# Summing the nine taps of image 0: three on TensorE, six on GpSimd, and the first two blocks of image 1 in the usual manner

## The chip, the cores and the metric

The kernel runs on one core of one Trainium2 chip. The metric is the device time of one launch in microseconds. Three runs of the kernel before took 2083.8, 2087.3 and 2087.73 us; their median is 2087.3 us.

## The reference

The input is 16 images of 256 channels and 56 x 56 pixels in fp32. Two residual layers follow each other, each with a group norm (32 groups) ahead of it:

```
def _L0_conv_ref(x, w1, gamma, beta, mean, var, w2, b2):      # 16 groups of 16 channels, 3x3 taps
    t = einsum('bchw,oc->bohw', x, w1)                        # 64 hidden units
    t = relu(t * scale + (beta - mean * scale))               # scale = gamma / sqrt(var + eps)
    weight = einsum('bchw,oc->bohw', t, w2) + b2              # one 3x3 kernel per pixel and group
    out = (weight * patches(pad(x))).sum(taps)
def _L1_conv_ref(x, weights):                                 # 256 -> 256 channels, 3x3, pad 1
    bin_w = mean(|w|, per output channel) * sign(w)
    return conv(x, bin_w)
x = x + _L0_conv_ref(_gn(x), ...)
x = x + _L1_conv_ref(_gn(x), weights)
```

## The kernel before, in words

An image is cut into seven blocks (NB) of eight rows. A block has 2 x 456 columns on 128 partitions: two halves of the channels, rows of 57 columns with the border. The blocks are counted through, so block g = 7 is the first of image 1. Layer 0 makes a block in these steps. ScalarE normalises the input (`normalise`). TensorE computes the hidden units (`hidden`), and ScalarE and VectorE make them T (`hidden`, `low_activations`). TensorE computes the per-pixel kernels in three tiles of three taps (`weight_tile`), and ScalarE and VectorE split each tile into a high and a low half (`high`, `low_rows`). TensorE spreads a tile's three taps over the channels into three PSUM banks (`broadcast`, L967, called the selection below); VectorE multiplies them with the shifted input (`products`, three calls per block called row 0, 1 and 2, and `last_product` for tap 8). The three banks serve all three rows, so the selection of a row waits until VectorE has used the row before (`prod_done`).

The products of taps 0 to 7 stand in the eight slots of PROD, of which there is one set; tap 8 of an early block stands in LAST. They have to be summed. In the usual manner GpSimd makes seven adds per block (L436). For the first blocks, called early (`early`, g < EARLY, which is 9 here), TensorE sums five taps by matmuls with the identity matrix (`add_products`, L1015): two matmuls for each tap, each recorded as two instructions. ScalarE then moves the sum from PSUM into X1 (`early_sum`, L552, recorded at L557), and GpSimd adds the taps 5, 6, 7 and 8 to it (`sum_block_early`, L391, recorded at L398).

Each engine works through its own list in the order in which the code calls, and waits on semaphores. Around the change these matter. VectorE may write a slot of PROD only when the block before has been summed out of it (`slots_free`, L691):

```
if row < 2:
    dve.wait_ge(tensor_added, ...)      # the last of this row's taps that TensorE sums
if row > 0:
    dve.wait_ge(added, (g - 1) * SUMS + max(POOL_TAPS.index(k) + 1 for k in taps if k in POOL_TAPS))
```

GpSimd starts on an early block when its early sum is there (`last_ready`), and VectorE's `last_product` of an early block waits until GpSimd has finished the block before. In one early block TensorE's list is: selection 0, hidden units of the next block, tile 2, selection 1, tile 0 of the next block, the matmuls of taps 0 and 1, selection 2, tile 1 of the next block, the matmuls of taps 2, 3 and 4. ScalarE has, beside its part of the chain, side work in image 0: the signs and magnitudes of the convolution's weights (`signs`, whose magnitudes GpSimd sums in `sum_abs`, L401), the statistics of image 1's input (`x_piece`), and those of the block before that GpSimd has finished (`x1_piece`, which waits for `added`).

The convolution of layer 1 (`convolve`, L986) lags: image 0's first block is convolved in the step of block 9, once the group statistics of image 0 are known. These need the last block of image 0 (`x1_piece(0, 0, 6)`, `channel_stats`, `group_average`, `group_variance`, `root`, `scale_and_bias`). From there TensorE has 72 convolution matmuls in every block, and GpSimd sums in the usual manner. The last image's convolution is done in another form at the end, which the change does not touch.

Of the kernel before, what the change touches and what calls it, by code (L numbers as in the profile page):

```python
# [71 lines left out]
def program(nc, x, w1t, bn, w2t, b2_rows, conv_w, tap_sel, group_avg, identity, half_scale, low_mask, out):  # L72
# [23 lines left out]
    with ExitStack() as ctx:  # L96
# [105 lines left out]
        TENSOR_TAPS = (0, 1, 2, 3, 4)  # L202
        POOL_TAPS = (5, 6, 7, 8)
        EARLY = NB + CONV_LAG
# [252 lines left out]
        def _(act):  # L457
# [94 lines left out]
            def early_sum(g, parity, j):  # L552

                if (g, j) == (NB, 0):
                    act.wait_ge(abs_summed, 1)
                act.wait_ge(tensor_added, (g + 1) * len(TENSOR_TAPS))
                act.activation(X1[:, parity, :, wide_of(j)], EARLY_SUM, ACT.Identity, bias=BACK[:, parity, 1:2], scale=1.0  # L557
                               ).then_inc(last_ready, 1)
# [22 lines left out]

            def step(im):
                for j in range(NB):
                    nxt = next_block(im, j)
# [8 lines left out]
                    if j == 0 and im.before:  # L593
                        x1_piece(im.n - 1, 1 - im.parity, NB - 1)
                    if norm_block(im, j):
                        normalise(*norm_block(im, j))
                    if nxt:
                        high(g, 0, buf)
                    if im.before and j == 1:
                        split(im.n - 1, 1 - im.parity, 0, 1)  # L600
                        split(im.n - 1, 1 - im.parity, 1, 0)
# [15 lines left out]
                    if im.here and early(im.n * NB + j):  # L617
                        early_sum(im.n * NB + j, im.parity, j)
                    if isinstance(im.n, int) and im.n == 0 and j < SIGN_PARTS:
                        signs(j)  # L620
# [30 lines left out]
        def _(dve):  # L651
# [39 lines left out]
            def slots_free(g, row):  # L691

                taps = range(TPT * row, min(TPT * row + TPT, SUMS))
                if early(g) or (isinstance(g, int) and g == EARLY):
                    if g > 0:
                        if row < 2:
                            dve.wait_ge(tensor_added, (g - 1) * len(TENSOR_TAPS)
                                        + max(TENSOR_TAPS.index(k) + 1 for k in taps if k in TENSOR_TAPS))
                        if row > 0:
                            dve.wait_ge(added, (g - 1) * SUMS + max(POOL_TAPS.index(k) + 1 for k in taps if k in POOL_TAPS))  # L700
                elif later(g - 1):
                    dve.wait_ge(added, (g - 1) * SUMS + TPT * row + len(taps))
# [121 lines left out]
            def step(im):  # L824
                n, parity = im.n, im.parity
                for j in range(NB):
# [30 lines left out]
                    if j == 0 and im.before:  # L857
                        channel_stats(1, n - 1)
# [7 lines left out]
                    if im.here:  # L866
                        last_product(g, j)
                        if not early(g):
                            final_term(g, parity, PROD[:, SUMS - 1, :, :], LAST_TAP)
                    if nxt:  # L870
                        low_rows(next_g, 1, buf)
# [71 lines left out]
        def _(pe):  # L943
# [82 lines left out]
            def keep_clock(count):  # L1026

                for _ in range(count):
                    pe.matmul(PS[:, BCAST, 0:BLK], X[:, 0, 0, 0:P], X[:, 0, 0, 0:BLK], start=True, stop=True)

            pe.wait_ge(first_loaded[0], 16)
            keep_clock(6)
            pe.wait_ge(consts_loaded, 16 * CONSTS)
            group_average(0, 0)
            keep_clock(4)
# [5 lines left out]

            def step(im):
                n, parity = im.n, im.parity
                for j in range(NB):
                    nxt, c = next_block(im, j), conv_block(im, j)
# [25 lines left out]
                    if im.here and early(g):  # L1071
                        add_products(g, 0, 1)
# [10 lines left out]
                    if j == 0 and im.before:  # L1083
# [5 lines left out]
                    if im.here and early(g):  # L1089
                        add_products(g, 2, 3, 4)  # L1090
                    if c:
                        convolve(c[0], c[2], 58, 72)
                    if isinstance(n, int) and (n, j) == (0, NB - 1):
                        sum_weights()
# [76 lines left out]
```

## Time and profile before

| quantity | value |
|---|---|
| median of three runs | 2087.3 us |
| the profiled execution, its own time | 2088.59 us |
| its span | 2086.8 us |
| mean granted TensorE clock | 0.98 |
| PE / DVE / ACT / POOL busy | 96% / 87% / 60% / 80% |
| chain that ended last: PE / ACT / DVE / issue | 72% / 7% / 7% / 6% |

Beside the span the profiled execution holds 1.8 us. PE is TensorE's matmuls, PEld its weight loads, DVE is VectorE, ACT is ScalarE, POOL is GpSimd. Busy shares are over the whole span; the first 200 us differ from the rest, so they are read by stretches of time and by the timeline. In the timeline a row gives the start, the duration (of the first to the last where several are merged), the instruction, and in brackets how long the engine had been idle before it and what released it. The clock of a stretch is a share of 2.4 GHz.

### The profile page before, as it was taken

Reading aid. Unit: us, or ns where it says so; the run is one execution under the profiler, and the core shown is the slowest. Engines: PE = TensorE matmul, PEld = TensorE weight load, DVE = VectorE, ACT = ScalarE, POOL = GpSimd, SP = SyncE. Lnnn points to the kernel's source line nnn. Section 1 sums busy time; section 2 is a strip of 40 time slices with the busy share of each in tenths; the row PEclk is TensorE's granted clock in tenths of the full one; section 3 lists DMA queues with packets and bytes.
Section 4 is the critical chain, followed back from the end, with each engine's and each line's share of the span. In section 5 each row is a group of like instructions: output and inputs, shape, how many; then the busy total and the mean of one; then the engine's idle time right before and its main releaser. Section 6 shows DMA issues by size and latency. Waiting matters only on the chain.

```text
span 2086.8 us, 32960 instructions
## 1 busy us (share of the span) xinstructions
PE 2002.2 (96%) x10788; PEld 972.7 (47%) x10788; DVE 1809.6 (87%) x2099; ACT 1244.4 (60%) x2122; POOL 1660.3 (80%) x789
## 2 busy tenths in 40 slices
PE   6777999999999999999999999999999999999999
PEld 2333444444444444444444444444444444444455
DVE  6677889899898989989898998989989888999866
ACT  5647566575755757566575655657575665755431
POOL 3565988888888888888888888888888888888861
PEclk8788999999999999999999999999999999999999
DMA  4010200202021020201102020020202002000001
GB/s 177 20 42 0 89 27 27 89 27 90 28 76 40 28 91 27 89 27 51 67 27 89 28 89 29 27 87 30 88 23 91 25 27 89 27 27 27 34 37 54
DMA packets 36161, 108.07 MB, mean 52 GB/s; under 512 B 2960, under 2 KB 30704, under 8 KB 31984
## 3 DMA queue, kind: packets, MB, share of 16 engines
q1 hardware_dynamic: 35952, 105.55, 13.2%
q8 instruction: 98, 1.61, 0.3%
q14 instruction: 111, 0.91, 0.1%
HBM read 54.16 MB, written 51.38 MB: 51 GB/s over the span
## 4 chain that ended last, share of the span: by engine, by line
PE 72%; ACT 7%; DVE 7%; issue 6%; ACTq 0%; DVEq 0%; POOL 0%
PE PS L997 57%; PE PS L963 5%; ACT JUNK_X L465 5%; PE PS L978 4%; PE PS L952 3%; PE PS L1108 3%; DVE HL L762 1%; ACT PS L534 1%; DVE PROD L721 1%; DVE WZ L754 1%; DVE PROD L740 1%; DVE PS L734 1%; ACT HL L540 1%; DVE PROD L723 0%; ACT WH L523 0%
## 5 line engine op out<-in xcount | busy, mean ns | idle before, releaser
L997 PE MATMUL PS<-HL,CW 128*128 128x456 f16 (+1 forms) x7560 | 1552.8, 355 | 15.5 <-DVE HL L762 15.0
L436 POOL TENSOR_TENSOR X<-X,PROD 128x912 f32<-128x912 f32 x618 | 1312.5, 2124 | 89.3 <-POOL X L436 49.1
L997 PEld LDWEIGHTS PS<-HL,CW 128*128 128x128 f16 x7560 | 710.5, 97 | 739.6 <-issue 97.9
L523 ACT ACTIVATE WH<-PS,B,MASK 96x456 f16<-96x456 f32 x336 | 243.9, 726 | 332.8 <-PE PS L963 330.9
L465 ACT ACTIVATE JUNK_X<-X 128x784 f16<-128x784 f32 (+1 forms) x464 | 411.0, 888 | 33.2 <-POOL X L398 22.6
L719 DVE TENSOR_TENSOR PROD<-PS,XN 128x2736 f32<-128x2736 f32 x112 | 336.7, 3006 | 60.1 <-PE PS L978 54.6
L436 POOL TENSOR_TENSOR X<-PROD 128x912 f32<-128x912 f32 x103 | 219.2, 2128 | 177.5 <-DVE PROD L719 177.5
L726 DVE TENSOR_TENSOR PROD<-PS,XN 128x1824 f32<-128x1824 f32 x112 | 230.3, 2056 | 83.9 <-PE PS L978 56.8
L512 ACT ACTIVATE T<-PS,BNF 64x228 f16<-64x228 f32 x224 | 120.3, 537 | 266.1 <-PE PS L952 263.0
L754 DVE SCALAR_TENSOR_TENSOR WZ<-PS,B,WH 96x456 f16<-96x456 f32 x336 | 228.5, 680 | 29.6 <-ACT WH L523 29.3
L721 DVE TENSOR_TENSOR PROD<-PS,XN 128x1824 f32<-128x1824 f32 x112 | 229.6, 2050 | 8.0 <-PE PS L978 5.9
L963 PE MATMUL PS<-T,W 128*96 128x456 f16 x672 | 191.9, 368 | 18.4 <-DVE WZ L754 15.6
L534 ACT ACTIVATE PS<-X,NORM_UP 128x448 f32<-128x448 f32 x210 | 150.8, 718 | 71.9 <-DVE HL L762 53.3
L978 PE MATMUL PS<-WZ,SEL 32*128 32x456 f16 x1008 | 125.1, 364 | 35.4 <-DVE PROD L719 17.2
L762 DVE TENSOR_TENSOR HL<-PS,HL 128x448 f16<-128x448 f32 x210 | 129.8, 618 | 26.9 <-ACT PS L534 26.9
L769 DVE SCALAR_TENSOR_TENSOR X<-PS,CSC,X 128x448 f32<-128x448 f32 x210 | 142.4, 678 | 10.2 <-PE PS L997 6.5
L398 POOL TENSOR_TENSOR X<-X,PROD 128x912 f32<-128x912 f32 x27 | 57.2, 2118 | 97.4 <-ACT X L557 96.0
L723 DVE SCALAR_TENSOR_TENSOR PROD<-PS,BACK,XN 128x912 f32<-128x912 f32 x112 | 129.4, 1156 | 0.0
L502 ACT ACTIVATE XN<-X,NORM_UP 128x896 f32<-128x896 f32 x112 | 125.8, 1124 | 1.5 <-DVE NORM_UP L689 1.5
L740 DVE SCALAR_TENSOR_TENSOR PROD<-PS,BACK,PROD 128x912 f32<-128x912 f32 x103 | 120.3, 1168 | 3.7
L540 ACT ACTIVATE HL<-X,NORM_UP 128x896 f16<-128x896 f32 x105 | 118.2, 1126 | 0.0
L963 PEld LDWEIGHTS PS<-T,W 128*96 128x96 f16 x672 | 79.2, 125 | 78.1 <-DVE T L747 17.2
(79 smaller groups left out, 1098.2 us busy)
## 6 DMA issues: line engine op xcount, KB each, us to landing
out_dram<-X SPq DMA_DIRECT2D x111, 448.0 KB, 2.9
X<-x_dram SPq DMA_DIRECT2D x30, 1568.0 KB, 9.6
X<-x_dram SPq DMA_DIRECT2D x4, 784.0 KB, 6.4
X<-conv_w_dram SPq DMA_DIRECT2D x1, 2304.0 KB, 11.4
out_dram<-X SPq DMA_DIRECT2D x2, 224.0 KB, 1.9
X<-w2t_dram SPq DMA_DIRECT2D x1, 144.0 KB, 7.2
SEL<-sel_dram SPq DMA_DIRECT2D x1, 72.0 KB, 6.6
GAVG<-group_avg_dram SPq DMA_DIRECT2D x1, 64.0 KB, 8.0
```

The source lines that it names most:

```text
L436: pool.tensor_tensor(acc, PROD[:, 0, :, :] if i == 1 else acc, PROD[:, k, :, :], ALU.add).then_inc(added, 2 if i == 1 else 1)
L465: act.activation(junk, src, func, accum_out=PART[:, kind, h, piece:piece + 1]).then_inc(sums_ready[kind], 1)
L523: act.activation(WH[:, buf, :], PS[0:TPT * WROWS, WTILE, 0:WIDE], ACT.Identity, bias=B2[:, 2, i:i + 1], scale=MASK[:, :]).then_inc(high_re ...
L534: act.activation(pixels_of_one(PS[:, UP, 0:WIDE]), pixels_of_one(X1[:, parity, t, wide_of(b)]), ACT.Identity, bias=bias, scale=scale).then ...
L719: dve.tensor_tensor(PROD[:, 0:3, :, :], weights(0, 3), shifted(j, 0, 3), ALU.mult).then_inc(prod_done, 3)
L721: dve.tensor_tensor(PROD[:, 3:6:2, :, :], weights(3, 2, 2), shifted(j, 3, 2, 2), ALU.mult).then_inc(prod_done, 2)
L726: dve.tensor_tensor(PROD[:, 6:8, :, :], weights(6, 2), shifted(j, 6, 2), ALU.mult).then_inc(prod_done, 2)
L754: dve.scalar_tensor_tensor(out=WZ[:, buf, i, :], in0=PS[0:TPT * WROWS, WTILE, 0:WIDE], scalar=B2[:, 1, i:i + 1], in1=WH[:, (buf + i) % 2, ...
L762: dve.tensor_tensor(pixels_of_one(HL[:, 1, t, inner(b)]), pixels_of_one(PS[:, UP, 0:WIDE]), pixels_of_one(HL[:, 0, t, inner(b)]), ALU.subt ...
L963: ins = pe.matmul(PS[0:TPT * WROWS, WTILE, 0:WIDE], W2[:, h, TPT * WROWS * i:TPT * WROWS * (i + 1)], T[:, buf, :], start=h == 0, stop=h == 1)
L978: ins = pe.matmul(PS[:, BCAST + r, 0:WIDE], SEL[rows, r, :], WZ[rows, buf, row, :], start=True, stop=True)
L997: ins = pe.matmul(PS[:, CONV + o, rows], CW[:, t, k, P * o:P * (o + 1)], HL[:, h, t, tap_of(b, k)][:, rows], start=first, stop=last)
```

## The change

The change touches the first nine blocks and a few lines ahead of them.

- TensorE sums the taps 0, 1 and 2 of an early block and GpSimd the taps 3, 5, 4, 6, 7 and 8, in this order. So row 1 and row 2 of VectorE's products wait only for GpSimd's adds of the block before, row 0 only for TensorE's.
- TensorE's matmuls of the three taps stand together behind selection 2 and tile 1 of the next block.
- ScalarE's step in image 0 is written out by itself: the signs come ahead of the next block's high halves, the early sum follows them, and image 1's statistics stand behind the early sum, two pieces in each of four blocks.
- The early blocks end with image 0 (EARLY is 7). The blocks 7 and 8 are summed in the usual manner: tap 8 goes through PSUM and `final_term`, and GpSimd makes seven adds.
- In block 7 ScalarE's sums of block 6 stand behind the normalisation and the first high half, and VectorE's `channel_stats` and TensorE's `group_average` stand later in their lists.
- TensorE's first matmuls, whose results are not used, wait for two loads in turn; those behind the first group average are twelve of 128 columns where there were four of 448.

The diff, cut to its core (the first `early_step` is ScalarE's, the second TensorE's):

```diff
-        TENSOR_TAPS = (0, 1, 2, 3, 4)
-        POOL_TAPS = (5, 6, 7, 8)
-        EARLY = NB + CONV_LAG
+        TENSOR_TAPS = (0, 1, 2)
+        POOL_TAPS = (3, 5, 4, 6, 7, 8)
+        EARLY = NB
...
             def early_sum(g, parity, j):
 
-                if (g, j) == (NB, 0):
-                    act.wait_ge(abs_summed, 1)
...
+            def early_step(im, j):
+
+                n, parity, b = next_block(im, j)
+                g, buf = n * NB + b, (parity + b) % 2
+                hidden(g, buf)
+                high(j, 2, (im.parity + j) % 2)
+                normalise(*norm_block(im, j))
+                if j < SIGN_PARTS:
+                    signs(j)
+                high(g, 0, buf)
+                if j >= 1:
+                    x1_piece(im.n, im.parity, j - 1)
+                if j == 4:
+                    root(0, im.n + 1)
+                high(g, 1, (buf + 1) % 2)
+                early_sum(j, im.parity, j)
+                if j < 4:
+                    for piece in (2 * j, 2 * j + 1):
+                        x_piece(im.n + 1, 1 - im.parity, piece)
...
-                    if j == 0 and im.before:
+                    if j == 0 and im.before and not second:
                         x1_piece(im.n - 1, 1 - im.parity, NB - 1)
                     if norm_block(im, j):
                         normalise(*norm_block(im, j))
                     if nxt:
                         high(g, 0, buf)
+                    if j == 0 and second:
+                        x1_piece(0, 0, NB - 1)
...
-                    if im.here and early(im.n * NB + j):
-                        early_sum(im.n * NB + j, im.parity, j)
-                    if isinstance(im.n, int) and im.n == 0 and j < SIGN_PARTS:
-                        signs(j)
...
                     if g > 0:
-                        if row < 2:
+                        if row == 0:
                             dve.wait_ge(tensor_added, (g - 1) * len(TENSOR_TAPS)
...
-                    if j == 0 and im.before:
+                    second = isinstance(n, int) and n == 1
+                    if j == 0 and im.before and not second:
                         channel_stats(1, n - 1)
...
                             final_term(g, parity, PROD[:, SUMS - 1, :, :], LAST_TAP)
+                    if j == 0 and second:
+                        channel_stats(1, 0)
...
             def keep_clock(count):
 
                 for _ in range(count):
-                    pe.matmul(PS[:, BCAST, 0:BLK], X[:, 0, 0, 0:P], X[:, 0, 0, 0:BLK], start=True, stop=True)
-
-            pe.wait_ge(first_loaded[0], 16)
-            keep_clock(6)
+                    pe.matmul(PS[:, UP, 0:P], GAVG[:, :], GAVG[:, :], start=True, stop=True)
+
+            for i in range(KT):
+                pe.wait_ge(first_loaded[i], 16)
+                for _ in range(3):
+                    pe.matmul(PS[:, UP, 0:BLK], X[:, 0, 0, 0:P], X[:, 0, 0, 0:BLK], start=True, stop=True)
             pe.wait_ge(consts_loaded, 16 * CONSTS)
             group_average(0, 0)
-            keep_clock(4)
+            keep_clock(12)
...
+            def early_step(im, j):
+
+                g, buf = j, (im.parity + j) % 2
+                n, parity, b = next_block(im, j)
+                next_g, next_buf = n * NB + b, (parity + b) % 2
+                broadcast(g, buf, 0)
+                if j == 5:
+                    pe.wait_ge(chain[0], STEPS + 3)
+                hidden(n, b)
+                weight_tile(g, 2, buf)
+                broadcast(g, buf, 1)
+                weight_tile(next_g, 0, next_buf)
+                if j == 4:
+                    pe.wait_ge(t_ready, g + 2)
+                    group_average(0, im.n + 1)
+                broadcast(g, buf, 2)
+                weight_tile(next_g, 1, next_buf)
+                add_products(g, 0, 1, 2)
+                if j == NB - 1:
+                    sum_weights()
...
-                    if im.here and early(g):
-                        add_products(g, 0, 1)
...
-                    if j == 0 and im.before:
+                    second = isinstance(n, int) and n == 1
+                    if j == 0 and im.before and not second:
                         if im.here:
                             pe.wait_ge(t_ready, g + 2)
                         group_average(1, n - 1)
                     if nxt:
                         weight_tile(next_g, 1, next_buf)
-                    if im.here and early(g):
-                        add_products(g, 2, 3, 4)
+                    if j == 0 and second:
+                        pe.wait_ge(t_ready, g + 2)
+                        group_average(1, 0)
```

TensorE's list in one block of image 0, before. The names are the tensors: `PS<-WZ,SEL` a selection, `PS<-XN,W` the hidden units, `PS<-T,W` a tile, `PS<-PROD,X` the matmuls that sum taps.

```order
L978 MATMUL PS<-WZ,SEL 128x456 x3
L952 MATMUL PS<-XN,W 64x228 x4
L963 MATMUL PS<-T,W 96x456 x2
L978 MATMUL PS<-WZ,SEL 128x456 x3
L963 MATMUL PS<-T,W 96x456 x2
L1022 MATMUL PS<-PROD,X 128x456 x4
L978 MATMUL PS<-WZ,SEL 128x456 x3
L963 MATMUL PS<-T,W 96x456 x2
L1022 MATMUL PS<-PROD,X 128x456 x6
```

Now:

```order
L1000 MATMUL PS<-WZ,SEL 128x456 x3
L974 MATMUL PS<-XN,W 64x228 x4
L985 MATMUL PS<-T,W 96x456 x2
L1000 MATMUL PS<-WZ,SEL 128x456 x3
L985 MATMUL PS<-T,W 96x456 x2
L1000 MATMUL PS<-WZ,SEL 128x456 x3
L985 MATMUL PS<-T,W 96x456 x2
L1044 MATMUL PS<-PROD,X 128x456 x6
```

The two groups of tap sums (four and six matmuls) are one group of six, and it stands at the end, so that selection 2 and tile 1 stand ahead of all of it.

ScalarE's list in one block of image 0, before. `T<-PS` and `PS<-PS` are the hidden units, `WH<-PS` a high half, `XN<-X` the normalisation, `JUNK_X` statistics, `X<-PS,BACK` the early sum, `CW<-X` and `X<-X` the signs and magnitudes.

```order
L512 ACTIVATE T<-PS,BNF 64x228 x2
L516 ACTIVATE PS<-PS,BNF 128x228
L523 ACTIVATE WH<-PS,B,MASK 96x456
L502 ACTIVATE XN<-X,NORM_UP 128x2x8x56
L523 ACTIVATE WH<-PS,B,MASK 96x456
L465 ACTIVATE JUNK_X,PART<-X 128x896 x2
L465 ACTIVATE JUNK_X,PART<-X 128x784 x4
L523 ACTIVATE WH<-PS,B,MASK 96x456
L557 ACTIVATE X<-PS,BACK 128x2x456
L548 ACTIVATE CW<-X 128x768
L550 ACTIVATE X<-X 128x768
```

Now (from the same place in a block):

```order
L512 ACTIVATE T<-PS,BNF 64x228 x2
L516 ACTIVATE PS<-PS,BNF 128x228
L523 ACTIVATE WH<-PS,B,MASK 96x456
L502 ACTIVATE XN<-X,NORM_UP 128x2x8x56
L548 ACTIVATE CW<-X 128x768
L550 ACTIVATE X<-X 128x768
L523 ACTIVATE WH<-PS,B,MASK 96x456
L465 ACTIVATE JUNK_X,PART<-X 128x896 x2
L523 ACTIVATE WH<-PS,B,MASK 96x456
L555 ACTIVATE X<-PS,BACK 128x2x456
L465 ACTIVATE JUNK_X,PART<-X 128x784 x4
```

The signs stand between the normalisation and the next block's first high half, and the four statistics of the input, which stood ahead of the early sum, stand behind it.

## Rows read from the trace of the kernel before

**Rows 1.** Windows: stretch, length, PE, PEld, DVE, ACT, POOL busy, clock, DMA, GB/s.

```profile
60.60:77.80 17.20, 13.65 (x45) 6.20 (x43) 11.88 (x10) 12.31 (x23) 10.25 (x5) 0.80 0.00 0
187.90:206.20 18.30, 15.47 (x84) 7.68 (x85) 14.39 (x15) 12.68 (x23) 17.18 (x9) 1.00 0.00 1
206.20:225.40 19.20, 19.18 (x100) 8.90 (x100) 15.82 (x16) 12.32 (x22) 18.65 (x9) 0.91 0.07 25
```

**Rows 2.** Timeline, block 2 of image 0: start, us, engine, line, instruction.

```profile
60.17 1.02 ACT L557 ACTIVATE X<-PS,BACK 128x912 f32<-128x912 f32 x1 [3.17 <-PE PS L1022]
...
61.27 6.52 POOL L398 TENSOR_TENSOR X<-X,PROD 128x912 f32<-128x912 f32 x3 [8.58 <-ACT X L557]
...
62.56 1.09 ACT L512 ACTIVATE T<-PS,BNF 64x228 f16<-64x228 f32 x2
...
65.66 2.04 DVE L721 TENSOR_TENSOR PROD<-PS,XN 128x1824 f32<-128x1824 f32 x1
...
65.89 0.97 PE L963 MATMUL PS<-T,W 128*96 128x456 f16 x2 [1.62 <-DVE WZ L754]
...
66.64 5.28 PE L1022 MATMUL PS<-PROD,X 128*128 128x456 f32 x8
...
68.70 0.68 DVE L754 SCALAR_TENSOR_TENSOR WZ<-PS,B,WH 96x456 f16<-96x456 f32 x1
...
70.45 0.34 PEld L1022 LDWEIGHTS PS<-PROD,X 128*128 128x128 f32 x1 [0.42 <-issue]
...
71.00 0.19 PEld L1022 LDWEIGHTS PS<-PROD,X 128*128 128x128 f32 x1 [0.21 <-issue]
...
72.33 2.06 DVE L726 TENSOR_TENSOR PROD<-PS,XN 128x1824 f32<-128x1824 f32 x1 [2.95 <-issue]
...
72.58 4.75 PE L1022 MATMUL PS<-PROD,X 128*128 128x456 f32 x12
```

**Rows 3.** Timeline, the early sums of blocks 0 and 6.

```profile
42.83 1.02 ACT L557 ACTIVATE X<-PS,BACK 128x912 f32<-128x912 f32 x1 [3.86 <-PE PS L1022]
...
145.79 1.02 ACT L557 ACTIVATE X<-PS,BACK 128x912 f32<-128x912 f32 x1 [3.86 <-PE PS L1022]
```

**Rows 4.** Timeline, where TensorE takes up work and its weight loads get shorter.

```profile
5.03 6.90 PE L1029 MATMUL PS<-X 128*128 128x448 f32 x12 [5.03 <-DMA X<-x_dram]
...
9.51 0.19 PEld L1029 LDWEIGHTS PS<-X 128*128 128x128 f32 x1 [0.25 <-issue]
...
151.83 3.22 PE L1022 MATMUL PS<-PROD,X 128*128 128x456 f32 x8
...
160.64 0.97 PE L963 MATMUL PS<-T,W 128*96 128x456 f16 x2
...
166.54 0.19 PEld L1022 LDWEIGHTS PS<-PROD,X 128*128 128x128 f32 x1 [0.24 <-issue]
```

**Rows 5.** Timeline, last product of block 0's middle row.

```profile
32.69 1.15 DVE L723 SCALAR_TENSOR_TENSOR PROD<-PS,BACK,XN 128x912 f32<-128x912 f32 x1
```

**Rows 6.** Timeline, TensorE before its first real matmuls.

```profile
13.96 3.25 PE L1029 MATMUL PS<-X 128*128 128x448 f32 x8
...
17.97 0.99 PE L952 MATMUL PS<-XN,W 128*64 128x228 f32 x8 [0.75 <-ACT XN L502]
```

**Rows 7.** Timeline, six adds of GpSimd in a row.

```profile
199.36 13.11 POOL L436 TENSOR_TENSOR X<-X,PROD 128x912 f32<-128x912 f32 x6
```

**Rows 8.** Timeline, image 1's first block: ScalarE's sums, then block 8's products.

```profile
155.66 0.95 ACT L465 ACTIVATE JUNK_X<-X 128x896 f16<-128x896 f32 x1 [6.01 <-POOL X L398]
...
157.54 1.12 ACT L502 ACTIVATE XN<-X,NORM_UP 128x896 f32<-128x896 f32 x1
...
159.19 0.84 ACT L465 ACTIVATE JUNK_X<-X 128x784 f16<-128x784 f32 x1
...
169.51 3.01 DVE L719 TENSOR_TENSOR PROD<-PS,XN 128x2736 f32<-128x2736 f32 x1 [3.10 <-PE PS L978]
```

**Rows 9.** Timeline, ScalarE's wait in image 1's third block.

```profile
197.24 0.95 ACT L465 ACTIVATE JUNK_X<-X 128x896 f16<-128x896 f32 x1 [1.99 <-POOL X L398]
```

More of the change, by code:

```diff
@@ L580, in _ @@
                 high(0, i, i % 2)
+            def early_step(im, j):
[16 more added lines that the diff above has]
+                        x_piece(im.n + 1, 1 - im.parity, piece)
             def step(im):
                 for j in range(NB):
-                    nxt = next_block(im, j)
+                    if im.here and early(im.n * NB + j):
+                        early_step(im, j)
+                        continue
+                    nxt, second = next_block(im, j), isinstance(im.n, int) and im.n == 1
                     if nxt:
@@ L1044, in step @@
                 for j in range(NB):
+                    if im.here and early(n * NB + j):
+                        early_step(im, j)
+                        continue
                     nxt, c = next_block(im, j), conv_block(im, j)
@@ L1088, in step @@
                         weight_tile(next_g, 1, next_buf)
-                    if im.here and early(g):
-                        add_products(g, 2, 3, 4)
+                    if j == 0 and second:
+                        pe.wait_ge(t_ready, g + 2)
+                        group_average(1, 0)
                     if c:
                         convolve(c[0], c[2], 58, 72)
-                    if isinstance(n, int) and (n, j) == (0, NB - 1):
-                        sum_weights()
             def part(q, o, idx):
```

## The prediction

> **What bounds the kernel now.** I read the windows first, then the timeline of one block of image 0, then the places where the change ends. In the windows the reader sees that only the first 190 us or so have anything to give: in a stretch of image 0 TensorE is busy 13.65 of 17.2 us at a clock of 0.80, while from the fourth block of image 1 on it is busy all the time [rows 1]. Whatever the change does early is carried through unaltered to the end. So the question is when the convolution starts, and how its first two blocks run.
>
> In image 0 the early sum marks the beat: it ends at 43.85 us for block 0 and at 146.81 us for block 6 [rows 3], six periods of 17.16 us. The timeline of block 2 shows what fills one. The selection of row 2 stands in TensorE's list behind eight instructions of tap sums that take 5.28 us, mostly at the low clock, so that VectorE waits 2.95 us for row 2; twelve more take 4.75 us at the high clock, and the early sum waits for them [rows 2]. A pair of load and matmul takes 0.76 us (0.34 busy, 0.42 idle on the loads' side) at 1.2 GHz and half of it at 2.4 GHz. GpSimd is not late: it starts 0.08 us behind the early sum and makes its first three adds in 6.52 us.
>
> **The change, part by part.** *The beat of image 0.* What is removed is plain: 8 of TensorE's 20 instructions per block, and VectorE's 2.95 us of waiting for row 2. What is added is a closed loop. Row 1 writes the slots of taps 3, 5 and 4, and now waits until GpSimd has made three adds of the block before; GpSimd starts only behind that block's early sum; and the tap sums of the new block stand behind selection 2, which waits for row 1's products. I follow one turn from the end E of an early sum, with the durations of [rows 2]:
>
> - GpSimd starts at 0.08 and has made three adds at 6.60. VectorE begins row 1 at 6.65.
> - From the start of row 1 to the start of the next row selection (L754) it is 3.04 us, and 0.68 more to its end: 10.37. Row 1's products are done by 9.75, so selection 2 starts at 9.8; tile 1 follows behind L754, with a tenth for the hand-over, at 10.45.
> - Tile to tap sums is 0.75 us at the low clock: the twelve instructions begin at 11.2.
> - At full speed they take 4.75 us; each one at the low clock adds 0.38. In this trace the weight loads get short 5.1 us after TensorE took up work (65.89 to 71.00) [rows 2], 4.5 us after it at the start and 5.9 us in block 7 [rows 4]. TensorE has been idle for some 3 us ahead of selection 2, more than the 1.62 us after which it runs at the low clock now. Counted from 9.8 the clock rises at 14.9 (14.3 to 15.7), after 4.9 (4.1 to 5.9) slow instructions: 6.6 us (6.3 to 7.0), to 17.8 (17.5 to 18.2).
> - The early sum follows 0.04 us later and takes 1.02 us: 18.9 (18.6 to 19.3). I take 18.8, since two of the three rises are the quick ones.
>
> So the loop through GpSimd is longer than the beat of today by 1.64 us, six times: +9.8 us (+8.6 to +12.8). Bounds outside these rows: all twelve at the high clock and tile 1 in half its 0.75 us give 16.7, or -2.8 us in all; all twelve at the low clock give 11.2 + 9.3 + 1.06 = 21.6, or +27 us.
>
> The Trainium skill has a rule on such bursts ("TensorE: Matmul & The Clock Gate", HAM oscillation): where each burst of matmuls is shorter than the wait ahead of it, each starts at half rate. The rows above agree: eight instructions in 5.28 us where twelve took 4.75. The same page (What's actually happening) holds the ramp to be under 1% of a kernel and not worth fitting; by that the sums take 4.75 us each time, which is the first rival below.
>
> ScalarE runs just beside this. Behind the early sum stand four statistics of 0.84 us [rows 8]; from the start of the hidden units to row 1 it is 3.10 us today [rows 2], so that side is ready at 3.36 + 3.10 = 6.46, just ahead of GpSimd's 6.65. If it slips by more than 0.2 us, the beat slips with it; and if GpSimd were faster, ScalarE would hold the beat nearly as long in four of the six periods. GpSimd's six adds take 13.11 us [rows 7], with the magnitudes about 15: no bound at 18.8. The statistics of the block before therefore end at about 15.1, ahead of the early sum's turn.
>
> *The first early sum.* Row 1 of block 0 ends at 33.84 us [rows 5]. By the same steps (selection 2 at 33.95, tile 1 at 34.55, sums from 35.3, five of them slow) they end at 41.9 and the early sum at 42.95 us: -0.9.
>
> *The start.* The four wide matmuls, eight instructions, take 3.25 us from 13.96, and the hidden units start at 17.97 [rows 6]. Twelve narrow ones are 24 instructions; by columns they take 128/448 of 0.41 us each, 2.8 us in all; if each has to wait for its own load of 0.19 us, 4.6 us, to 18.6. The range is 0 to +0.6; I take +0.1, nearest to the columns, since the loads lie beside the matmuls there.
>
> *Block 7.* From the early sum of block 6 to the products of block 8 it is 169.51 - 146.81 = 22.7 us today: GpSimd ends 8.85 us after the sum, and ScalarE's sums, a normalisation and a high half (3.53 us from 155.66 to 159.19), then image 2's statistics and the small steps follow; at the end VectorE waits 3.10 us for TensorE's tap sums, which now are gone [rows 8]. GpSimd now ends at 0.08 + 13.11 = 13.2, that is 4.3 later. From there it was 169.51 - 3.10 - 155.66 = 10.75 us; the normalisation and the high half have moved ahead, so that of the 3.53 us 1.65 go: 9.1. Sum 22.3: -0.4 us. What is gained by the wait is given back by GpSimd's longer list. Block 8's step (18.4 us) hangs on ScalarE and VectorE and keeps its length.
>
> *The first blocks with convolution.* In the stretch from 187.9 to 206.2 TensorE is busy 15.47 of 18.3 us at the high clock, and in the next it loses 9% of 19.2 us, 1.7 us, to the clock [rows 1]. ScalarE's 1.99 us of waiting for GpSimd [rows 9] lie on the way to that idle time, and go, since GpSimd has no early sum to wait for. Against that, TensorE comes out of two blocks without tap sums and will start the convolution at the low clock: five microseconds at half speed cost 2.5. So 15.5 + 2.5 = 18.0 against 18.3, and the 1.7 us behind it are saved where the idle time was: -2.0 us. Bounds: -4.0 (no slow start) and +0.5 (slow start of 6 us, nothing behind it).
>
> **The sum.** -0.9 + 9.8 + 0.1 - 0.4 - 2.0 = +6.6 us. Against the profiled execution's own 2088.59 us that is 2095.2; the median of the runs lies 1.3 us lower, so I predict 2093.9 us. With the bounds of the rows (8.6 to 12.8 for the beat, 0.6 for the start, 2 either way for the convolution) this case runs from 2090 to 2100 us.
>
> **The rivals.**
>
> 1. *The tap sums run at the high clock (faster).* Shorter bursts in one piece could meet a fast engine. For it: at 151.83 us eight instructions took 3.22 us, all at the high clock [rows 4]. Against it: the idle time ahead of selection 2 gets longer. Beat 16.7: -2.8; the first sum ends at 40.7, -3.1; block 7 -0.4; convolution with no slow start -4.0. Together -10: about 2077 us. It decides from a beat of 17.7 down, where the clock would have to rise within 3 us of selection 2; the quickest rise in the rows is 4.5. Chance 0.08.
> 2. *No change.* The clock rises at the quick end in most blocks (beat 18.2, since the phase differs from block to block) and the convolution gives its full 4 us: -0.9 + 6.2 + 0.1 - 0.4 - 4.0 = +1, about 2088 us. For it: the rises in the rows scatter by 1.4 us. Chance 0.25.
> 3. *TensorE stays slow for all of the sums.* Beat 21.6: +26.6; the first sum +1.8; the rest as forecast: about 2113 us. For it: selection 2 and the tile are short and leave a gap between them. Against it: in each case of the rows the clock rose within 6 us. Chance 0.05.
> **How the numbers follow.** The forecast has 0.62. 0.2% of this kernel is about 4.2 us, what a measurement can tell from no change: slower means over 2091.5, faster under 2083.1. Slower holds rival 3 and nearly all of the forecast (its range begins just under the mark): 0.67; faster holds rival 1 and a little that I don't see: 0.10; the rest, 0.23, is no change. The range for 8 in 10 is 2085 to 2101 us.
>
> **What would show it.** In the profile after: the early sums follow each other at 18.6 to 19.3 us; VectorE's row 1 waits for GpSimd (some 2 us per block, which no row of today shows); TensorE's twelve tap sums take over 6 us in a piece, with weight loads of 0.34 us in the first five and 0.19 us behind them; GpSimd's wait for the early sum is about 4 us; block 8's products start 22.3 us behind the last early sum; the first convolution matmuls show double time. It is wrong if the beat is under 17.7 us, if row 1 does not wait for GpSimd, or if ScalarE's early sum comes late behind the statistics.

## The result: slower by 0.38%, as forecast

The changed kernel takes 2094.53 us (median of six runs, 2093.13 to 2096.32), the kernel before 2086.97 us on the same chip (six runs, 2083.8 to 2088.5). The ratio is 1.0038, with a 95% interval from 1.0025 to 1.0051: slower by 7.6 us. Forecast were 2093.9 us and +6.6 us. The profiled execution after takes 2094.16 us, its span is 2092.4 us, 5.6 us longer than the span before, at a mean clock of 0.971.

The windows of the kernel after, with the columns of [rows 1], answer to those rows: two beats of image 0, the step of block 8, and the first two stretches with convolution.

```profile
62.77:80.99 18.22, 10.24 (x37) 4.35 (x35) 12.06 (x11) 12.21 (x24) 14.47 (x7) 0.72 0.00 0
80.99:100.32 19.33, 11.36 (x37) 4.78 (x35) 12.05 (x11) 12.19 (x23) 14.47 (x7) 0.74 0.00 0
178.40:196.90 18.50, 7.42 (x31) 2.18 (x27) 16.06 (x22) 13.17 (x22) 17.95 (x9) 0.50 0.00 0
196.90:214.30 17.40, 16.93 (x89) 8.28 (x91) 14.78 (x15) 12.32 (x22) 15.98 (x9) 0.93 0.00 0
214.30:231.60 17.30, 17.30 (x97) 8.29 (x97) 15.32 (x15) 12.31 (x22) 14.94 (x8) 1.00 0.07 27
```

TensorE has less to do in a beat (10.24 and 11.36 us where it was 13.65 of 17.2), at a lower clock, and yet the beat is longer. The early sums (L555 now), where [rows 3] showed block 0 and 6, tell by how much:

```profile
42.40 1.02 ACT L555 ACTIVATE X<-PS,BACK 128x912 f32<-128x912 f32 x1 [4.95 <-PE PS L1044]
61.75 1.02 ACT L555 ACTIVATE X<-PS,BACK 128x912 f32<-128x912 f32 x1 [2.48 <-PE PS L1044]
79.97 1.02 ACT L555 ACTIVATE X<-PS,BACK 128x912 f32<-128x912 f32 x1 [1.35 <-PE PS L1044]
99.30 1.02 ACT L555 ACTIVATE X<-PS,BACK 128x912 f32<-128x912 f32 x1 [2.48 <-PE PS L1044]
...
155.05 1.02 ACT L555 ACTIVATE X<-PS,BACK 128x912 f32<-128x912 f32 x1 [1.34 <-PE PS L1044]
```

The beats alternate between 19.35 and 18.22 us; their mean over six is (155.05 - 42.40) / 6 = 18.78 us, against 17.16 before. Each early sum waits for TensorE's tap sums (L1044). The timeline of one beat, from the end of an early sum at 80.99 on, shows the loop that answers to [rows 2]:

```profile
81.06 10.89 POOL L398 TENSOR_TENSOR X<-X,PROD 128x912 f32<-128x912 f32 x5 [3.30 <-ACT X L555]
85.91 0.79 DVE L766 SCALAR_TENSOR_TENSOR T<-T,PS 64x228 f16<-64x228 f16 x2 [2.46 <-ACT PS L516]
86.74 0.69 DVE L773 SCALAR_TENSOR_TENSOR WZ<-PS,B,WH 96x456 f16<-96x456 f32 x1
87.70 2.06 DVE L740 TENSOR_TENSOR PROD<-PS,XN 128x1824 f32<-128x1824 f32 x1 [0.27 <-POOL X L398]
90.97 0.56 PE L1000 MATMUL PS<-WZ,SEL 32*128 32x456 f16 x3 [2.44 <-DVE PROD L742]
91.48 0.99 PE L985 MATMUL PS<-T,W 128*96 128x456 f16 x2
92.27 7.00 PE L1044 MATMUL PS<-PROD,X 128*128 128x456 f32 x12
96.07 0.34 PEld L1044 LDWEIGHTS PS<-PROD,X 128*128 128x128 f32 x1 [0.42 <-issue]
96.81 0.19 PEld L1044 LDWEIGHTS PS<-PROD,X 128*128 128x128 f32 x1 [0.40 <-issue]
```

GpSimd starts 0.07 us behind the early sum; row 1 (L740) starts 6.71 us behind it, just when three adds are done; selection 2 stands at 9.98, the tap sums at 11.28, and they take 7.00 us, their loads getting short only at 96.81; the early sum at 99.30 waits for them. In the other kind of beat the same twelve take 5.87 us:

```profile
72.76 0.57 PE L1000 MATMUL PS<-WZ,SEL 32*128 32x456 f16 x3 [2.44 <-DVE PROD L742]
74.05 5.87 PE L1044 MATMUL PS<-PROD,X 128*128 128x456 f32 x12
75.58 0.34 PEld L1044 LDWEIGHTS PS<-PROD,X 128*128 128x128 f32 x1 [0.42 <-issue]
76.32 0.19 PEld L1044 LDWEIGHTS PS<-PROD,X 128*128 128x128 f32 x1 [0.41 <-DVE PROD L745]
```

The clock rises 3.6 us behind selection 2 here and 5.8 us behind it there. By the 0.38 us that a slow instruction costs, 5.87 - 4.75 is three slow ones and 7.00 - 4.75 is six; up to the start of the sums the two beats agree (row 1 at 6.71 us, sums at 11.28 us behind the early sum's end in both).

At the end of the early blocks, where [rows 8] showed the kernel before, ScalarE waits for GpSimd, then makes all its sums in a row ahead of the last high half, and VectorE's row 0 of block 8 (L738) follows:

```profile
169.31 0.95 ACT L465 ACTIVATE JUNK_X<-X 128x896 f16<-128x896 f32 x1 [7.29 <-POOL X L398]
...
176.23 0.71 ACT L523 ACTIVATE WH<-PS,B,MASK 96x456 f16<-96x456 f32 x1
...
176.97 0.69 DVE L773 SCALAR_TENSOR_TENSOR WZ<-PS,B,WH 96x456 f16<-96x456 f32 x1 [5.33 <-ACT WH L523]
...
178.44 3.01 DVE L738 TENSOR_TENSOR PROD<-PS,XN 128x2736 f32<-128x2736 f32 x1
```

The first convolution matmuls come at the low clock, and ScalarE's sums two blocks later, which waited 1.99 us in [rows 9], wait for nothing:

```profile
197.12 2.22 PE L1019 MATMUL PS<-HL,CW 128*128 128x456 f16 x6 [0.26 <-DVE HL L781]
...
204.86 0.94 ACT L465 ACTIVATE JUNK_X<-X 128x896 f16<-128x896 f32 x1
```

### The profile page after: what moved, and what is told of

The parts are those of the page before. It is cut to its first block, busy times and chain, and to the rows that moved or that the text cites. A ratio compares the mean times of both kernels' runs of the same rounds, so it can differ in the third digit from the quotient of the medians.

```text
span 2092.4 us, 32827 instructions
## 1 busy us (share of the span) xinstructions
PE 1963.3 (94%) x10708; PEld 953.6 (46%) x10708; DVE 1812.6 (87%) x2101; ACT 1240.9 (59%) x2120; POOL 1702.7 (81%) x809
## 3 DMA queue, kind: packets, MB, share of 16 engines
q8 instruction: 98, 1.61, 0.3%
## 4 chain that ended last, share of the span: by engine, by line
PE 70%; ACT 7%; DVE 7%; issue 6%; POOL 1%; ACTq 0%; DVEq 0%; POOLq 0%
PE PS L1019 55%; ACT JUNK_X L465 5%; PE PS L985 5%; PE PS L1000 4%; PE PS L974 3%; PE PS L1154 3%; DVE HL L781 1%; ACT PS L534 1%; DVE PROD L740 1%; DVE WZ L773 1%; DVE PROD L759 1%; DVE PS L753 1%; ACT HL L540 1%; DVE PROD L742 0%; ACT WH L523 0%
## 5 line engine op out<-in xcount | busy, mean ns | idle before, releaser
L436 POOL TENSOR_TENSOR X<-X,PROD 128x912 f32<-128x912 f32 x630 | 1337.9, 2124 | 90.6 <-POOL X L436 50.4
L738 DVE TENSOR_TENSOR PROD<-PS,XN 128x2736 f32<-128x2736 f32 x112 | 336.6, 3006 | 61.8 <-PE PS L1000 54.5
L436 POOL TENSOR_TENSOR X<-PROD 128x912 f32<-128x912 f32 x105 | 223.5, 2128 | 180.1 <-DVE PROD L738 180.1
L740 DVE TENSOR_TENSOR PROD<-PS,XN 128x1824 f32<-128x1824 f32 x112 | 229.5, 2049 | 12.8 <-POOL X L398 8.5
L742 DVE SCALAR_TENSOR_TENSOR PROD<-PS,BACK,XN 128x912 f32<-128x912 f32 x112 | 129.4, 1156 | 0.0
L1000 PEld LDWEIGHTS PS<-WZ,SEL 32*128 32x128 f16 x1008 | 34.7, 91 | 200.4 <-issue 178.9
L398 POOL TENSOR_TENSOR X<-X,PROD 128x912 f32<-128x912 f32 x35 | 74.0, 2114 | 57.1 <-ACT X L555 54.9
```

Source lines behind the costliest of these rows:

```text
L436: pool.tensor_tensor(acc, PROD[:, 0, :, :] if i == 1 else acc, PROD[:, k, :, :], ALU.add).then_inc(added, 2 if i == 1 else 1)
L738: dve.tensor_tensor(PROD[:, 0:3, :, :], weights(0, 3), shifted(j, 0, 3), ALU.mult).then_inc(prod_done, 3)
L740: dve.tensor_tensor(PROD[:, 3:6:2, :, :], weights(3, 2, 2), shifted(j, 3, 2, 2), ALU.mult).then_inc(prod_done, 2)
L1000: ins = pe.matmul(PS[:, BCAST + r, 0:WIDE], SEL[rows, r, :], WZ[rows, buf, row, :], start=True, stop=True)
```

## The experiments

None of the kernels leaves out a part of the computation. "Against before" is the median against the median of the kernel before on the same chip; the changed kernel stands at +7.6 us.

| run | median us | against before | ratio, 95% interval |
|---|---|---|---|
| e1 end of the early blocks alone | 2081.03 | -5.9 | 0.9973 [0.9963, 0.9983] |
| e2 sums ahead | 2080.45 | -6.5 | 0.9966 [0.9955, 0.9977] |
| e3 sums and early sum ahead | 2078.24 | -8.7 | 0.9950 [0.9932, 0.9967] |
| e4 clock kept | 2083.33 | -3.6 | 0.9981 [0.9971, 0.9992] |
| e5 sums split | 2068.81 | -17.1 | 0.9916 [0.9899, 0.9932] |
| e6 block 7's statistics ahead | 2090.51 | +4.6 | 1.0026 [1.0016, 1.0037] |
| e7 row 1 waits for five adds | 2125.95 | +40.1 | 1.0193 [1.0172, 1.0213] |
| e8 input statistics ahead | 2095.89 | +10.0 | 1.0044 [1.0028, 1.0061] |
| e9 e5 and e6 | 2065.47 | -22.6 | 0.9893 [0.9877, 0.9908] |
| e10 e9 with four taps on TensorE | 2055.51 | -32.5 | 0.9848 [0.9835, 0.9862] |

**e1: the end of the early blocks alone.** The kernel before with the usual manner for blocks 7 and 8 and the moved statistics, but still five taps on TensorE.

```diff
-        EARLY = NB + CONV_LAG
+        EARLY = NB
...
+                    if j == 0 and second:
+                        x1_piece(0, 0, NB - 1)
...
```

> The kernel before with one part of the change alone: the blocks 7 and 8 are summed in the usual manner; image 0 stays as it was (five taps on TensorE, sums in two groups). My reading: the beat of image 0 stays 17.16 us; GpSimd ends block 6 at 8.9 us behind its early sum, block 8's products follow 9.1 us later instead of 13.9, so 4.7 us are gained there, and about 2 us more (1.4 to 3) in the first two blocks with convolution: 2080 us against 2087. Rival one: this part is worth only what was seen behind block 6 in the changed kernel, some 3.3 us: 2083.7. Rival two: this part is what made the change slower: over 2090.

2081.03 us. This part of the change is a gain. From the last early sum (146.10) to row 0 of block 8 (164.09) it is 18.0 us, as expected, where the changed kernel needs 22.4. So the rest of the change (three taps and their order, ScalarE's order in image 0, the first matmuls) costs 13.5 us on top of it.

```profile
145.08 1.02 ACT L555 ACTIVATE X<-PS,BACK 128x912 f32<-128x912 f32 x1 [3.86 <-PE PS L1026]
...
164.09 3.01 DVE L720 TENSOR_TENSOR PROD<-PS,XN 128x2736 f32<-128x2736 f32 x1
```

**e2: the sums ahead of the tile.** The twelve instructions move from behind tile 1 to right behind selection 1.

```diff
                 broadcast(g, buf, 1)
+                add_products(g, 0, 1, 2)
...
                 weight_tile(next_g, 1, next_buf)
-                add_products(g, 0, 1, 2)
```

> The changed kernel with TensorE's tap sums moved from behind selection 2 to just behind selection 1, ahead of the next block's tile 0; nothing else. My reading (the loop: early sum, three adds of GpSimd, row 1, selection 2, tap sums, early sum): the loop is cut, the early sum then waits for what stands ahead of it on ScalarE, the statistics of the block before, which wait for all six adds: beat 13.2 + 1.9 + 0.7 + 1.0 = 16.8 us instead of 18.8, so 2082 to 2084 us. Rival (ScalarE's four statistics behind the early sum set the beat): 18.5 or more, 2093. Rival (the number of TensorE's instructions and its clock alone set the beat): unchanged, 2094.

2080.45 us, 1.5 us under the best end of its range; the mean beat is 16.98, expected were 16.8. Row 0's products are ready long before row 1 may start, so the sums now stand in a time in which TensorE waited, though they run as slowly as before (6.8 to 7.6 us). ScalarE's rows show what is late next: the early sum comes straight behind the statistics and a high half, with no wait for TensorE:

```profile
70.23 0.95 ACT L465 ACTIVATE JUNK_X<-X 128x896 f16<-128x896 f32 x1
...
72.11 0.71 ACT L523 ACTIVATE WH<-PS,B,MASK 96x456 f16<-96x456 f32 x1
72.73 1.01 ACT L555 ACTIVATE X<-PS,BACK 128x912 f32<-128x912 f32 x1
```

**e3: the early sum ahead of the high halves too.** On top of e2's move:

```diff
+                early_sum(j, im.parity, j)
                 high(g, 0, buf)
...
                 high(g, 1, (buf + 1) % 2)
-                early_sum(j, im.parity, j)
```

> As the run before, and ScalarE's early sum also moved ahead of the next block's first high half and of the statistics of the block before. My reading: neither loop is left; the beat is GpSimd's six adds with the magnitudes (15.0 us) or the chain row 0, selection 1, tap sums, tile 0, selection 2, row 2, tap 8 (14.5 to 16.5 us, by the clock): 2067 to 2077 us. Rival (ScalarE's statistics): 18.5, 2093. Rival (only TensorE's clock counts): 2090 or more.

2078.24 us, a miss: the beat is 17.06, not 16.5 or less. The early sum waits for the slow sums, and the high half, VectorE's split and row 2 now wait behind it:

```profile
70.55 1.02 ACT L555 ACTIVATE X<-PS,BACK 128x912 f32<-128x912 f32 x1 [4.34 <-PE PS L1044]
71.47 0.72 ACT L523 ACTIVATE WH<-PS,B,MASK 96x456 f16<-96x456 f32 x1
72.22 0.69 DVE L773 SCALAR_TENSOR_TENSOR WZ<-PS,B,WH 96x456 f16<-96x456 f32 x1 [4.56 <-ACT WH L523]
...
80.46 7.06 PE L1044 MATMUL PS<-PROD,X 128*128 128x456 f32 x12
```

I had priced only what the move takes away, not what it puts behind a 7 us burst: early sum, high half, split and row 2. Not all of this delay is the early sum's: the next block's tile 0 stands behind the burst in TensorE's list, as it did in e2, and starts only at 70.35. By e2's 0.58 us from there to the high half, the early sum adds about half a microsecond (an estimate).

**e4: the clock kept.** The changed kernel with matmuls whose results are not used in TensorE's idle time.

```diff
                 broadcast(g, buf, 1)
+                keep_clock(12)
                 weight_tile(next_g, 0, next_buf)
+                keep_clock(8)
```

> The changed kernel with unused matmuls of 128 columns (12 behind selection 1, 8 behind the next block's tile 0, into a bank nobody reads) in the time in which TensorE waits, so that the clock stays at 2.4 GHz. My reading: the loop stays, but tile 1 and the twelve tap sums run at full speed, 4.75 us instead of 5.9 or 7.0: beat 16.7 instead of 18.8, 2081 to 2084 us. Rival (the wait for GpSimd or ScalarE alone sets the beat and the sums are hidden): 2094, no change. Rival (the unused matmuls run at the low clock and get in the way of selection 2): 2096 or more.

2083.33 us. TensorE gets more work and the kernel 11.2 us faster than the changed one: the sums take 4.75 us in six of seven blocks.

```profile
69.20 4.75 PE L1044 MATMUL PS<-PROD,X 128*128 128x456 f32 x12
...
71.54 0.95 ACT L465 ACTIVATE JUNK_X<-X 128x896 f16<-128x896 f32 x1 [4.37 <-POOL X L398]
...
74.04 1.00 ACT L555 ACTIVATE X<-PS,BACK 128x912 f32<-128x912 f32 x1
...
137.23 6.45 PE L1044 MATMUL PS<-PROD,X 128*128 128x456 f32 x12
```

Four beats are 16.8 us, as rival 1 had it (16.7). In them the early sum no longer waits for the sums (done at 73.95): ScalarE is busy until 74.04 with the statistics of the block before, which wait for GpSimd's six adds, and a high half. So 16.8 us is the beat of this second loop, which also holds e2, and the loop through the sums is no longer than that. The last two beats are 17.6 and 18.4. In the first of them the unused matmuls run slow themselves (24 in 4.57 us from 113.11) and tile 0 starts behind them at 117.52, which makes selection 2 late; the last has slow sums again.

**e5: the sums split.** Each tap's four instructions fill another gap, behind selection 1, tile 0 and tile 1. ScalarE takes the input statistics ahead of the early sum and the sums of the block before behind it.

```diff
...
                 broadcast(g, buf, 1)
+                add_products(g, 0)
                 weight_tile(next_g, 0, next_buf)
+                add_products(g, 1)
...
-                add_products(g, 0, 1, 2)
+                add_products(g, 2)
```

> The changed kernel with the tap sums of a block spread over three places in TensorE's list (tap 0 behind selection 1, tap 1 behind the next block's tile 0, tap 2 behind tile 1), and on ScalarE the input's statistics ahead of the early sum, the statistics of the block before behind it. My reading: only four instructions of 12 are left in the loop through GpSimd: 10.45 to tile 1, 0.4 to 0.75, 1.6 to 3.0 for the sums, 1.06 for the early sum: 13.5 to 15.3, so that GpSimd itself (six adds and the magnitudes, 15.0) sets the beat; the first early sum 4 us sooner: 2066 to 2074 us. Rival (the chain row 0, selections, row 2, tap 8 without any wait for GpSimd sets the beat, as in the run with the early sum ahead): 17 us, 2078 to 2082.

2068.81 us, inside the range. Neither of the two moves was run alone; e2 and e4 show that with the statistics of the block before ahead of the early sum the beat stays at 16.8 us or more. GpSimd, which waited some 4 us per block, now does not pause from block 2 to block 5 and sets the beat, 14.89 us:

```profile
83.68 10.90 POOL L398 TENSOR_TENSOR X<-X,PROD 128x912 f32<-128x912 f32 x5
94.71 2.12 POOL L398 TENSOR_TENSOR X<-X 128x912 f32<-128x912 f32 x1
96.79 1.83 POOL L410 TENSOR_TENSOR X<-X 128x768 f32<-128x768 f32 x1
98.57 10.90 POOL L398 TENSOR_TENSOR X<-X,PROD 128x912 f32<-128x912 f32 x5
```

**e6: block 7's input statistics ahead.** In the changed kernel three pieces (six sums) of image 2's input move to where ScalarE waits for GpSimd in block 7.

```diff
                     if j == 0 and second:
+                        for piece in (0, 1, 2):
+                            x_piece(2, 0, piece)
                         x1_piece(0, 0, NB - 1)
...
```

> The changed kernel with one move in block 7: ScalarE's six statistics of image 2's input stand ahead of the sums of block 6, in the 7 us in which it waits for GpSimd there. My reading: the products of block 8 follow the early sum of block 6 after 17.6 us instead of 22.4, 4.8 us sooner, and all of it reaches the end: 2089 to 2090.5 us against 2094.5. Rival (that stretch is set by GpSimd's list, and the statistics lie beside it): no change, 2094.5.

2090.51 us. Block 8 starts 17.6 us behind the last early sum instead of 22.4, as expected, and ScalarE's wait is down to 2.27 us. But not all of the 4.8 us reaches the end: block 8's step takes 19.43 us instead of 18.45, as its row 1 (L742 here) now waits for GpSimd's adds of block 7. The run gains 4.0 us, so the rival was right about a fifth of it.

```profile
168.90 0.95 ACT L465 ACTIVATE JUNK_X<-X 128x896 f16<-128x896 f32 x1 [2.27 <-POOL X L398]
...
173.26 3.01 DVE L740 TENSOR_TENSOR PROD<-PS,XN 128x2736 f32<-128x2736 f32 x1 [0.29 <-POOL X L436]
...
179.83 2.06 DVE L742 TENSOR_TENSOR PROD<-PS,XN 128x1824 f32<-128x1824 f32 x1 [0.88 <-POOL X L436]
```

**e7: the wait made longer.** The order of GpSimd's taps makes row 1 wait for five adds instead of three; nothing else differs.

```diff
-        POOL_TAPS = (3, 5, 4, 6, 7, 8)
+        POOL_TAPS = (6, 7, 3, 5, 4, 8)
```

> The changed kernel with GpSimd's order 6, 7, 3, 5, 4, 8, so that row 1 of the next block waits for five adds instead of three; the work is the same. My reading (the loop goes through these adds): two adds more, 4.35 us in each of six beats, 23.1 instead of 18.8, and 26 us in all: 2118 to 2122 us. Rival (ScalarE's statistics or TensorE set the beat and GpSimd's adds lie beside it): 10.9 us would still be too late for them, but by less: 2100 to 2108. No wait for GpSimd at all: 2094.5.

2125.95 us (two runs), 4 us over its range. Two adds are 4.4 us; the beat grows by 5.1, from 18.78 to (185.50 - 42.43) / 6 = 23.85. The loop holds, and the further 0.7 us are the clock: in these six beats all sums take 7.05 to 7.19 us, none is quick, where their mean was 6.44.

```profile
42.43 1.02 ACT L555 ACTIVATE X<-PS,BACK 128x912 f32<-128x912 f32 x1 [5.97 <-PE PS L1044]
...
102.11 2.06 DVE L740 TENSOR_TENSOR PROD<-PS,XN 128x1824 f32<-128x1824 f32 x1 [4.64 <-POOL X L398]
...
106.68 7.15 PE L1044 MATMUL PS<-PROD,X 128*128 128x456 f32 x12
...
185.50 1.02 ACT L555 ACTIVATE X<-PS,BACK 128x912 f32<-128x912 f32 x1 [6.26 <-PE PS L1044]
```

**e8: ScalarE taken out of the race.** The four input statistics move from behind the early sum to ahead of the sums of the block before, so that only GpSimd can hold row 1.

```diff
                 high(g, 0, buf)
+                if j < 4:
+                    for piece in (2 * j, 2 * j + 1):
+                        x_piece(im.n + 1, 1 - im.parity, piece)
...
                 early_sum(j, im.parity, j)
-                if j < 4: ...
```

> The changed kernel with ScalarE's four statistics of the input ahead of the statistics of the block before, instead of behind the early sum. My reading: ScalarE is then ready for row 1 some 3.4 us sooner, but GpSimd's three adds hold row 1 all the same: beat 18.6 to 18.8, no change within 2 us (2092.5 to 2095). Rival (the statistics behind the early sum hold row 1): beat 15.5 to 16, 2077 us.

2095.89 us, within the 2 us of no change, though 0.9 over the range. Row 1 now waits some 2.7 us for GpSimd instead of 0.27, and the beat is the same, (155.77 - 43.05) / 6 = 18.79: it was GpSimd that held row 1, and ScalarE's side was ready 0.27 us before it. Of the 1.4 us more, 1.2 stand in block 0, whose sums take 7.08 us here instead of 5.89.

```profile
43.05 1.02 ACT L555 ACTIVATE X<-PS,BACK 128x912 f32<-128x912 f32 x1 [5.75 <-PE PS L1044]
...
88.40 2.06 DVE L740 TENSOR_TENSOR PROD<-PS,XN 128x1824 f32<-128x1824 f32 x1 [2.71 <-POOL X L398]
...
155.77 1.02 ACT L555 ACTIVATE X<-PS,BACK 128x912 f32<-128x912 f32 x1 [2.48 <-PE PS L1044]
```

**e9 and e10: a version that beats both.** e9 is e5 with e6. e10 gives TensorE a fourth tap, since in e9 GpSimd is the one that is never idle from block 2 on. The diff is e10 against e9:

```diff
-        TENSOR_TAPS = (0, 1, 2)
-        POOL_TAPS = (3, 5, 4, 6, 7, 8)
+        TENSOR_TAPS = (0, 1, 2, 3)
+        POOL_TAPS = (5, 4, 6, 7, 8)
...
-                        if row == 0:
+                        if row < 2:
...
-                add_products(g, 2)
+                add_products(g, 2, 3)
...
```

> The two moves together: tap sums split over three places with ScalarE's new order in image 0, and image 2's statistics ahead of the sums of block 6 in block 7. My reading: the two gains lie one behind the other on the path, so they add: 2068.8 - 4.6 = 2064 us (2062 to 2066), 23 us under the kernel before. Rival (with the shorter image 0 another engine holds block 7, so that the second move brings nothing): 2068 to 2069.

> As the run before, with tap 3 summed by TensorE behind tap 2 as well, so that GpSimd has five adds per block. My reading: GpSimd, which sets the beat of 14.9 us there, falls to 10.9 + 1.9 = 12.8, and the loop through row 1 (two adds of wait, eight instructions behind tile 1) or VectorE's chain sets it at 13.7 to 14.6: 2058 to 2063 us. Rival (eight instructions at the low clock behind tile 1 make the loop as long as GpSimd's list was): 2064 to 2068.

e9 takes 2065.47 us, as expected, and e10 2055.51 us: 32.5 us, 1.5%, under the kernel before, and 2.5 us better than the best end of its range. GpSimd's rows in e10 show five adds where there were six, and a short wait again:

```profile
80.87 8.71 POOL L398 TENSOR_TENSOR X<-X,PROD 128x912 f32<-128x912 f32 x4 [0.60 <-ACT X L555]
89.72 2.12 POOL L398 TENSOR_TENSOR X<-X 128x912 f32<-128x912 f32 x1
...
94.36 8.73 POOL L398 TENSOR_TENSOR X<-X,PROD 128x912 f32<-128x912 f32 x4 [0.75 <-ACT X L555]
```

Between e9 and e10 the beat falls from 14.49 to 13.57 us (-5.5 in six), and from the last early sum to row 0 of block 8 it is 17.89 us instead of 20.41 (-2.5). The second term was not in the expectation: in e9 GpSimd starts on block 6 behind its own backlog, 2.9 us after the early sum, in e10 1.0 us after it. Nor was a third: block 8's step takes 18.46 us instead of 19.43, and the two steps behind it 34.31 instead of 35.40.

## Why the prediction was right, and which sizes were off

The mechanism was the forecast one: a closed loop from GpSimd's adds through row 1 and selection 2 to slow tap sums. Place by place, the trace of after less the trace of before:

| step | predicted us | measured us |
|---|---|---|
| start, to row 0 of block 0 | +0.1 | +1.18 |
| block 0, to its early sum | -0.9 | -1.61 |
| six beats | +9.8 | +9.69 |
| last early sum to row 0 of block 8 | -0.4 | -0.33 |
| block 8's step | 0 | -0.01 |
| the next two steps, with convolution | -2.0 | -2.94 |
| sum | +6.6 | +5.98 |

At the end the spans differ by 5.6 us and the medians by 7.6 us, since the profiled execution of before lay 1.6 us above its median and that of after 0.4 us below. That the forecast median (2093.9) and the measured one (2094.53) lie 0.6 us apart is partly luck: the start was 1.1 us longer than forecast, block 0 and the convolution 0.7 and 0.9 us shorter, and the runs of the changed kernel alone spread over 3.2 us.

- *The beat.* Predicted 18.8, measured 18.78; the steps inside it agree within 0.2 us (row 1 at 6.65 and 6.71, selection 2 at 9.8 and 9.98, start of the sums at 11.2 and 11.28, length of the sums 6.6 and, in the mean, 6.44). But no single beat is near 18.8: the 4.9 slow instructions were in truth 3 and 6 in turn, so three beats have the 18.2 us of rival 2 and three the 19.3 us of the forecast's slow end. The quick rise, 3.6 us behind selection 2, is quicker than any of the rises of 4.5 to 5.9 us that the forecast went by; that the mean came out is luck too. e8 shows the loop through GpSimd, e7 its slope, e4 the share of the clock: with quick sums four beats are 16.8 us. So rival 1 failed on its condition (the clock does not rise by itself in time) and not on its price of a beat; its whole sum, 2077 us, e4 does not reach (2083.33).
- The outcome that the Trainium skill's rule on short bursts describes ("TensorE: Matmul & The Clock Gate", HAM oscillation), a slow start of every burst, is seen here: all seven bursts begin slow. Its condition, a burst shorter than the wait ahead of it, is not met: TensorE waits 2.07 to 5.12 us ahead of selection 2 and then works some 10 us without a pause (90.97 to 101.01 in the block shown). The advice on the same page of the Trainium skill not to fit the ramp, since it is under 1% of a kernel (What's actually happening), is right on the size, 11.2 us of 2094.5 by e4, or 0.5%; but this change moves the time by 0.38%, and without the ramp its sign would have come out wrong, as e4 is 3.6 us faster than before.
- *The sentence on row 1's wait was off.* I wrote that row 1 waits for GpSimd some 2 us per block. By the prediction's own working ScalarE is ready at 6.46 and GpSimd at 6.65, so the wait had to be 0.2; measured are 0.20 to 0.27 us in the four blocks with input statistics and 2.23 to 2.68 in the other three. The time that VectorE loses there stands in the row before, as 2.46 us of waiting for ScalarE, and reading that row as the cause would be a mistake: e8 took it away and nothing was gained.
- *The start.* The 24 narrow instructions took 2.92 us, predicted 2.8. But the constants came later in this execution (VectorE's first use of them at 14.10 instead of 13.32 us), and block 0's first tile ran slow, 0.97 us instead of 0.56. Both differ from execution to execution: from that first use to row 0 of block 0 it takes 13.35 us here, and with the same code 12.95 us in e2, e7, e8 and e10 and 13.3 to 13.4 us in the others; with the old code it took 12.95 us in before and 14.24 us in e1. So what the new first matmuls are worth cannot be read from these traces.
- *Block 0* gained more since only three of its twelve tap-sum instructions were slow (5.89 us), not five.
- *Block 7* came as forecast: what the wait for tap sums cost is given back by GpSimd's two more adds. e1, where GpSimd has four adds in block 6, takes 18.0 us; e6, with the six adds and only ScalarE's statistics moved, 17.6 us, of which 1.0 is lost again in the next step.
- *The convolution* gained 0.9 us more than forecast. The term that was mis-sized is the slow start: the stretch from 196.90 loses 7% of 17.40 us, 1.2 us, to the clock, and not 2.5. What it replaces was sized rightly: no wait in ScalarE, and no loss in the stretch behind it (clock 1.00, TensorE busy all the time).

## What to carry to other kernels

When work moves from one engine to another, close the loop: follow one turn from the buffer's release through every queue back to the release, and ask where the moved block stands in each list; here the kernel with three taps in one piece, late in TensorE's list, loses 7.6 us, and with the same taps spread over the gaps, and ScalarE's list put in the order in which they fill, it gains 17 us. A short burst behind a wait has to be priced with its slow start (here three or six of twelve instructions), so it belongs where the engine would wait anyway. Then move work until no engine of the loop is without a pause: the fourth tap gave back to TensorE was worth another 10 us.

## What the runs showed of the hardware

- In this execution the clock's rise alternates with the beat: 3.6 and 5.8 us behind selection 2 in turn, so that beats of 18.22 and 19.35 us follow each other. e6 shows the same turns. In e8 the first burst is a slow one (7.08 us) and the turns are swapped; in e7, with beats of 23.9 us, all bursts are slow (6.91 to 7.19 us).
- Added matmuls made the kernel faster (e4): 20 unused ones per block bring the sums from 5.87 or 7.00 us to 4.75 in six of seven blocks.
- A whole step at 1.2 GHz cost nothing: from 178.40 to 196.90 TensorE is busy 7.42 of 18.5 us at a clock of 0.50, VectorE 16.06, and block 8's step is as long as before (18.45 and 18.46 us), where TensorE's clock was 0.82.
- Narrow fp32 matmuls of 128 columns took 0.12 us per recorded instruction (24 in 2.92 us), which is 128/448 of the wide ones' 0.41 us, at a clock of 1.00 in both; had each waited for a load of 0.19 us, it would have been 4.6 us.
